# Square roots, reciprocals and right sides put earlier in the projection stage, forty turns of the identity ahead of it, and the last two steps row by row

### What is the reference?

```python
def reference(x, adj, weight):            # x 8x2048x128, adj 2048x2048, weight 128x128x7, f32
    h = relu(layernorm(x, axis=-1))       # no scale or shift; eps 1e-5
    p1 = einsum('ij,bjc->bic', adj, h)    # three hops of the same adjacency,
    p2 = einsum('ij,bjc->bic', adj, p1)   # each listed twice (adj0 = adj1 = adj)
    p3 = einsum('ij,bjc->bic', adj, p2)
    parts = stack([h, p1, p2, p3, p1, p2, p3], axis=3)
    return x + einsum('bnik,iok->bno', parts, weight)
```

### What was edited?

The square root of units u+1 and u+2 is issued ahead of the scaling of unit u (odd u), not behind it, and their reciprocal right behind the VectorE part of unit u, not at the head of unit u+1. Right side k belongs to unit 12 + 2k (before 13 + 2k); its sum is issued on GpSimd one unit ahead, and its high part stands on ScalarE between batches 1 and 2 of the scaling. The first left panel is split at unit 28 instead of unit 30. TensorE turns the identity 40 times into an otherwise idle bank before the first unit. The last two steps are run as two rows: all 24 matmuls of one row block, then all 24 of the other.

```diff
-EARLY = {13 + 2 * k: k for k in range(QB)}
+EARLY = {12 + 2 * k: k for k in range(QB)}
+WARM = 40
@@ GpSimd
-                if u in EARLY:
-                    sum_right(EARLY[u])
+                if u + 1 in EARLY:
+                    sum_right(EARLY[u + 1])
@@ TensorE
+            def last_pass():
+                t = STEPS - 2
+                for i in range(2):
+                    e = STEPS - 2 + i
+                    pe.wait_ge(evicted, e - 3)
+                    bank = ps_hop[e % 4]
+                    for jb in range(QB):
+                        g, j = divmod(jb, 4)
+                        if j == 0:
+                            pe.wait_ge(a_ready, t + g + 1)
+                        slot = (QB * (TOTAL - 1) + jb) % RING
+                        u_hi, u_lo = r_ring[:, slot, 0, :], r_ring[:, slot, 1, :]
+                        cols = slice((2 * j + i) * P, (2 * j + i + 1) * P)
+                        hi, lo = a_hi[:, (t + g) % 2, cols], a_lo[:, (t + g) % 2, cols]
+                        nc.tensor.matmul(bank[:], hi, u_lo, start=jb == 0, stop=False)
+                        nc.tensor.matmul(bank[:], hi, u_hi, start=False, stop=False)
+                        last = nc.tensor.matmul(bank[:], lo, u_hi, start=False, stop=jb == QB - 1)
+                    last.then_inc(hop_done, 1)
             pe.wait_ge(ident_ready, 1)
+            for _ in range(WARM):
+                nc.tensor.transpose(ps_proj[:, 5, 0:P], ident[:], ident[:])
             turn(0)
...
-            for t in range(STEPS):
+            for t in range(STEPS - 2):
                 step(t)
+            last_pass()
@@ ScalarE, keep_terms, within the loop over batches b
                     last.then_inc(kept, 1)
+                    if b == 1 and u in EARLY:
+                        right_hi(EARLY[u])
+                    if b == 1 and u == UNITS - 4:
+                        left_hi(0)
@@ ScalarE, loop over units
-                keep_terms(u)
                 if u % 2 and u + 2 < UNITS:
                     std_dev(u + 1)
-                if u in EARLY:
-                    right_hi(EARLY[u])
-                if u == UNITS - 2:
-                    left_hi(0)
+                keep_terms(u)
@@ VectorE
             turned_lo(0)
+            inverse_std(0)
             stats(2)
             for u in range(UNITS):
                 if u + 1 < UNITS:
                     turned_lo(u + 1)
-                if u % 2 == 0:
-                    inverse_std(u)
                 place_terms(u)
+                if u % 2 and u + 2 < UNITS:
+                    inverse_std(u + 1)
                 if u + 3 < UNITS:
                     stats(u + 3)
                 if u in EARLY:
                     right_lo(EARLY[u])
-                if u == UNITS - 2:
+                if u == UNITS - 4:
                     left_lo(0)
```

### Where does the old version spend its time?

One profiled execution on the slowest core, in us unless ns is written; L12 is line 12 of the kernel. 1 busy time (PEld: TensorE's weight loads), 2 busy tenths in 40 slices (PEclk: granted clock), 3 DMA queues, 4 the chain that ended last, 5 costly groups with the idle time before them and its releaser, 6 DMA issues.

```text
span 1046.6 us, 12519 instructions
## 1 busy us (share of the span) xinstructions
PE 1026.5 (98%) x4544; PEld 841.5 (80%) x4544; DVE 643.8 (62%) x1002; ACT 363.5 (35%) x603; POOL 364.1 (35%) x231
## 2 busy tenths in 40 slices
PE   7998899999999999999999999999999999999998
PEld 5866688888888888888888888888888888888887
DVE  6887756878668556455555455565665555555542
ACT  5888822232222332223322233222332223322221
POOL 3334213788647246400222002454621213312110
PEclk9999999999999999999999999999999999999999
DMA  5767555888999548822223422647533335434431
GB/s 182 242 217 242 208 215 181 279 284 292 322 312 316 223 154 310 301 91 91 101 101 126 152 86 79 221 181 299 177 107 131 141 111 195 147 131 141 150 111 71
DMA packets 62188, 194.21 MB, mean 186 GB/s; under 512 B 6448, under 2 KB 6448, under 8 KB 59824
## 3 DMA queue, kind: packets, MB, share of 16 engines
q1 hardware_dynamic: 51760, 164.06, 45.1%
q10 hardware_dynamic: 10368, 29.36, 7.3%
HBM read 145.16 MB, written 48.23 MB: 185 GB/s over the span
## 4 chain that ended last, share of the span: by engine, by line
PE 86%; ACT 8%; issue 2%; DVE 2%; DMA 1%; POOL 0%; SPq 0%; DVEq 0%; ACTq 0%; POOLq 0%
PE ps_turn L537 14%; PE ps_turn L539 14%; PE ps_proj L537 14%; PE ps_turn L538 14%; PE ps_proj L539 14%; PE ps_proj L538 14%; ACT a_raw L582 3%; ACT u_blocks L588 2%; ACT r_ring L561 1%; DMA a_sums<-a_raw 1%; ACT u_blocks L585 1%; DVE r_ring L697 1%; ACT r_ring L617 0%; DVE r_ring L708 0%; DMA a_raw<-panels 0%
## 5 line engine op out<-in xcount | busy, mean ns | idle before, releaser
L598 ACT ACTIVATE a_hi<-a_raw 128x1024 fp32r<-128x1024 f32 x168 | 178.5, 1062 | 636.0 <-PE ps_proj L539 303.1
L703 DVE TENSOR_TENSOR a_lo<-a_raw,a_hi 128x1024 fp32r<-128x1024 f32 x168 | 227.9, 1357 | 235.9 <-ACT a_hi L598 235.9
L459 POOL TENSOR_TENSOR r_sum<-u_blocks 128x512 f32<-128x512 f32 x120 | 176.6, 1481 | 421.5 <-DVE r_ring L708 421.5
L537 PE MATMUL ps_turn<-r_ring,a_hi 128*128 128x512 f32 x672 | 261.5, 389 | 1.6 <-DVE a_lo L703 1.6
L537 PE MATMUL ps_proj<-r_ring,a_hi 128*128 128x512 f32 x672 | 261.5, 389 | 0.2 <-DVE a_lo L703 0.2
L539 PE MATMUL ps_turn<-r_ring,a_lo 128*128 128x512 f32 x672 | 261.4, 389 | 0.0
L538 PE MATMUL ps_proj<-r_ring,a_hi 128*128 128x512 f32 x672 | 261.4, 389 | 0.0
L539 PE MATMUL ps_proj<-r_ring,a_lo 128*128 128x512 f32 x672 | 261.4, 389 | 0.0
L538 PE MATMUL ps_turn<-r_ring,a_hi 128*128 128x512 f32 x672 | 261.4, 389 | 0.0
L537 PEld LDWEIGHTS ps_turn<-r_ring,a_hi 128*128 128x128 f32 x672 | 126.1, 188 | 28.2 <-DVE a_lo L703 2.1
L537 PEld LDWEIGHTS ps_proj<-r_ring,a_hi 128*128 128x128 f32 x672 | 126.1, 188 | 26.8 <-issue 0.7
(11 more groups left out here) (44 smaller groups left out, 550.4 us busy)
## 6 DMA issues: line engine op xcount, KB each, us to landing
a_raw<-panels SPq DMA_DIRECT2D x128, 512.0 KB, 5.2
a_raw<-a_sums SPq DMA_DIRECT2D x80, 512.0 KB, 3.2
a_sums<-a_raw ACTq DMA_DIRECT2D x40, 512.0 KB, 5.3
u_blocks<-y_spill SPq DMA_DIRECT2D x18, 1024.0 KB, 7.6
y_spill<-a_raw SPq DMA_DIRECT2D x32, 512.0 KB, 3.0
a_raw<-x_units SPq DMA_DIRECT2D x48, 256.0 KB, 3.8
out<-u_blocks ACTq DMA_DIRECT2D x32, 256.0 KB, 2.0
x_more<-x_units SPq DMA_DIRECT2D x8, 256.0 KB, 3.4
```

Of the source, the lines that this page charges most:

```text
L459: nc.gpsimd.tensor_tensor(r_sum[:, r_sum_slot(j), :], home(n // NP, used[0], blk), home(n // NP, used[1], blk), ALU.add if sign > 0 else A ...
L537: nc.tensor.matmul(bank[:], hi, u_lo, start=jb == 0, stop=False)
L598: nc.scalar.activation(a_hi[:, t % 2, :], a_raw[:, raw_slot(t, 0), :], ACT.Copy).then_inc(a_hi_ready, 1)
L703: nc.vector.tensor_tensor(a_lo[:, t % 2, :], a_raw[:, raw_slot(t, 0), :], a_hi[:, t % 2, :].bitcast(F32), ALU.subtract).then_inc(a_ready, 1)
```

### What were the times without the change?

| what | value |
|---|---|
| median of 3 runs | 1049.09 us (1049.01 to 1050.37) |
| profiled execution: own time, span | 1048.54 us, 1046.6 us |
| busy share: PE, VectorE, ScalarE, GpSimd | 98%, 62%, 35%, 35% |
| PE busy in 20:40 us | 20.00 of 20.00 us |
| PE busy in 60:80, 80:100, 100:120 us | 17.64, 17.75, 17.72 of 20.00 us each |
| PE busy in 140:160 and 1000:1020 us | 20.00 of 20.00 us each |
| starts of three projection matmuls: 10.11 to 10.96 us, and 12.93 group (12.70 to 13.15 us) | about 0.43 us and about 0.23 us apart |
| ScalarE waits for the reciprocal (L673), 40 to 124 us | 14.3 us in 10 waits |
| last matmul starts; last two evictions; mean eviction (L728) | 1042.89 us; begin at 1042.71 us; 681 ns |
| store of one output block, issue to landing | 2.0 us (median) |

### What happened to the run time?

Change in run time: -1.2%.

| what | before | changed |
|---|---|---|
| median (range) | 1049.35 us (1049.01 to 1050.37) | 1037.4 us (1036.41 to 1038.29) |
| profiled execution: span | 1046.6 us | 1036.3 us |
| TensorE turns unit 12, unit 31 | 45.57, 120.77 us | 45.53, 111.67 us |
| first matmul of the hop steps | 128.60 us | 117.64 us |
| last matmul starts | 1042.89 us | 1032.66 us |

The ratio of the changed kernel to the kernel before is 0.9879, 95% interval [0.9865, 0.9894], some 12 us. The traced execution of the changed kernel was the slowest of its four (1038.29 us), so the two traces lie 10.3 us apart; the other 1.7 us stand in executions that left no trace. In the traces nearly all of the gain lies in one stretch: units 12 to 31 of the projection stage.

A forecast was written before the change was run, and what follows sets the result against it. The projection stage, not TensorE, was taken to set the pace from 60 to 128 us, with VectorE the next limit. Sum: 1049.1 - 6.5 - 1.5 - 0.3 = 1040.8 us; predicted 1041 us, range 1037 to 1046.

The forecast's parts named there:

- The reciprocal's wait: Projection stage, each pair of units: ScalarE waits 1.40 to 1.74 us for its reciprocal on VectorE; this wait should go.
- The eight pairs with a right side: Projection stage: four pairs of 8.48 us and four of 7.91 us fall to VectorE's 7.2 us, 8.0 us, counted as 6.5.
- New small waits: Projection stage: right sides inside the scaling may make new small waits, so 6.5 us is counted instead of 8.0.
- feared waits for VectorE: Scaling in the projection stage: right sides inside it return the reciprocal's gain; with slow turns 1052 us, slower 0.05.
- The first left panel earlier: First hop step: its wait of 1.64 us for the left remainder, made two units earlier, goes; 1.5 us.
- The forty turns: Kernel start: probably about 6.5 us, first unit from 6.2 to about 8 us, full-pace matmuls worth 1.5 us; net about zero.
- The row-by-row end: Last two steps: spares one eviction's overlap and a shared store; 0.3 us.

### Why the forecast fell short: right cause, one term too small

The main cause of the measured 12 us is the order of square root and reciprocal. Put alone into the kernel before, it took 1039.82 us against 1048.85 us beside it, 9.0 us less, and the hop steps started at 118.40 us instead of 128.60; the whole change starts them at 117.64 us. The forecast was 1041 us (1037 to 1046), 8.3 us less; measured were 1037.4 us, at the lower edge, and by the ratio (0.9879 x 1049.09 = 1036.4 us) just below it.

- **The reciprocal's wait sets the pace of the stage and goes.** Right. ScalarE waited 14.3 us for it between 40 and 124 us; in the changed kernel it waits for TensorE's matmuls instead, mostly 0.2 to 0.4 us at a time.
- **The eight pairs with a right side: VectorE is the next limit, 7.2 us is reached, 8.0 us are gained, and 6.5 are counted because of new small waits.** This step failed; it is the term that was mis-sized. The eight pairs (first scaling of unit 12 to that of unit 28) took 65.57 us before and 56.29 us in the changed kernel: 9.3 us, and 9.8 us with the order changed alone (55.75 us). VectorE was not the next limit: with the order alone it was busy 12.56 of 13.62 us in two ordinary pairs, and the 6.9 us read as its own work held a right side's remainder of 1.44 us, which takes 0.66 us where nothing stretches it. The four ordinary pairs came down to TensorE's own pace, 6.40 to 6.58 us, and gave 5.8 us where the forecast had 2.8. The four pairs of units 16 to 23, which write one term to a separate buffer and give ScalarE one more instruction for each batch, came down to ScalarE's own work, 7.1 us a pair (28.34 us for four, in the kernel before already), so that 7.2 us was nearly right there by luck; but one wait for a store of terms, 2.1 us, took part of it, and they gave 3.5 us where the forecast had 5.2.
- **New small waits, since the right sides sit inside the scaling: 1.5 us deducted.** The feared waits for VectorE did not come, and the remainder fell from a median of 1.28 us to 0.66 us. The one new wait was that for the store.
- **The right sides' new place.** Alone it gave 4.0 us (1044.89 against 1048.85 us), on top of the order next to nothing: with the right sides put back, the hop steps started at 117.55 us, and at 117.48 us in the changed kernel beside it (1040.04 and 1038.36 us, intervals overlapping). Both moves shorten the same wait for the reciprocal, so their gains do not add.
- **The first left panel earlier: 1.5 us.** Too large. TensorE's wait of 1.64 us did go, but the better order alone had shortened it to 0.6 us, and with the split put back to unit 30 in the changed kernel the hop steps started 0.70 us later. Waits within the hop steps took 0.7 us of the whole lead, above all one of 0.57 us for a left remainder that took 3.08 us beside a GpSimd sum and not 1.21 us.
- **The forty turns: net about zero.** As forecast against the trace of the kernel before, partly by luck: they last until about 8.6 us, the units start at 8.59 us instead of 6.22, the projection matmuls then stand 0.23 us apart from the second on, and unit 2 is turned at 13.48 instead of 13.39 us. But that trace had the earliest start of four without the turns (13.39 to 14.93 us). Left out of the changed kernel, unit 2 is turned at 14.42 us and the hop steps start 0.8 us later.
- **The row-by-row end: 0.3 us.** Too large: from the last matmul's start to the end it took 3.71 us before and 3.64 us after.

What stays open: without the turns the ratio to the kernel before was 0.9916, with the left panel late 0.9912, with the order alone 0.9918, and with everything 0.9879 and 0.9881, about 3 us lower. The traces show less: hop steps 0.7 to 0.9 us later, spans of 1036.8 to 1037.6 us against 1036.3 and 1036.5. The first three were timed beside each other, the last two at other times, and each kernel's executions spread over 2 to 4 us, so how the last 3 us divide between these parts is not settled.

That two engines stretch each other is seen where the remainder (VectorE, two operands from SBUF) started 0.38 us behind a centring on GpSimd: it took 1.21 us instead of 0.66, ending 0.55 us after the centring. Where it started first, the centring took 1.40 instead of 1.04 us, ending 0.90 us after the remainder. The Trainium skill, "SBUF — State Buffer", section "SBUF: two separate sides", says that the two share a pair of ports as an exclusive lock: the first holds it for the whole instruction, the other blocks. By that rule the second would end 0.66 and 1.04 us after the first, and the trace agrees to within 0.15 us.

### What carries over to other kernels?

When a small value (here a reciprocal of 0.19 us) stands at the end of another engine's queue, look at what lies ahead of it there, and issue it a unit sooner; the gain is the wait of the consumer, up to the next limit. Look for that limit among all engines and in each kind of period: here it was TensorE's 6.4 us in ordinary pairs and ScalarE's 7.1 us in those with a separate buffer. A period less its idle times (7.91 less 0.98 us on VectorE) can still hold an instruction that another engine stretches. Don't deduct waits that no row shows. Two moves that shorten the same chain are to be priced together, not added, and a faster stage meets new limits (here a store's landing).

### What did the runs show of the hardware?

- At the start matmuls of 512 columns stood 0.43 us apart until about 12.2, 12.0, 14.1 or 14.9 us in four traces with nearly the same work, and 0.23 us apart after; the profile's granted clock reads 1.00 all the while. Behind forty turns of the identity they stood 0.23 us apart from the second on (10.94 us).
- Forty turns of 128 columns took 7.23 us, 0.18 us each: less than four turns suggest at the slow start (1.08 us). The eight turns right behind them took 1.04 us.
- The order in which two instructions start decides which one pays: the same remainder took 0.66 us when it came 0.16 us ahead of GpSimd's centring, and 1.21 us (0.38 us behind its start) or 1.44 us (0.15 us behind) when it came second.
